# A gate and the input's statistics moved within a pass, a copy turned into a transfer, and segment sums as two f32r products

## The edit

The tiles of a pass gain an entry `ms`, one tile ahead of `mn`. VectorE takes the statistics of tile `ms` and normalises it in the second half of the pass, around and after `m_gate`, and GpSimd's part of them moves likewise. The gate of z is computed at the end of the pass before, behind `m_silu_bc`. The input for the residual is no longer copied by ScalarE from `x_in` but loaded again from memory by a transfer into `x_m`. GpSimd splits the context (`x_split`) ahead of the last multiplication of the probabilities instead of behind it. The segment sums are two products of f32r operands in one accumulation, for which GpSimd splits dt*A in a high and a low part and multiplies each with the mask.

```diff
@@
+            def load_xm(t):
+                after(sp, s["m_x1"], t)
...
+                sp.dma_start(x_m[:], x_t[t]).then_inc(s["xm_loaded"].sem, 16)
@@ sync body
-                if not isinstance(i, int) or i + 1 < TILES:
-                    load_x(i + 1)
+                if not isinstance(i, int) or i + 2 < TILES:
+                    load_x(i + 2)
+                if not isinstance(i, int) or i < TILES:
+                    load_xm(i)
@@ gpsimd
                 g.tensor_tensor(dts[:, 9, :], dts[:, 11, :], a_neg[:], ALU.mult).then_inc(s["m_dtA"].sem, 1)
+                after(pool, s["m_Rl"], t)
+                g.tensor_tensor(dtA_hi[:], dts[:, 11, :], a_neg[:], ALU.mult).then_inc(s["m_dAh"].sem, 1)
+                after(pool, s["m_dtA"], t + 1)
+                after(pool, s["m_dAh"], t + 1)
+                g.tensor_tensor(dtA_lo[:], dts[:, 9, :], dtA_hi[:].bitcast(F32), ALU.subtract).then_inc(s["m_dAl"].sem, 1)
@@
-                g.tensor_tensor(seg[:], bcast(causal[:, :].unsqueeze(1), [P, NHM, SEQ]),
-                                bcast(dts[:, 9, :].unsqueeze(2), [P, NHM, SEQ]), ALU.mult).then_inc(s["m_R"].sem, 1)
+                g.tensor_tensor(seg_hi[:], bcast(causal[:, :].unsqueeze(1), [P, NHM, SEQ]),
+                                bcast(dtA_hi[:].bitcast(F32).unsqueeze(2), [P, NHM, SEQ]), ALU.mult).then_inc(s["m_Rh"].sem, 1)
+                g.tensor_tensor(seg_lo[:], bcast(causal[:, :].unsqueeze(1), [P, NHM, SEQ]),
+                                bcast(dtA_lo[:].unsqueeze(2), [P, NHM, SEQ]), ALU.mult).then_inc(s["m_Rl"].sem, 1)
@@ gpsimd body
                 if f is not None:
                     f_norm(f)
-                if mn is not None:
-                    m_norm(mn)
+                if xa is not None:
+                    x_split(xa)
                 if xb is not None:
                     x_prob(xb, 0)
                     x_prob(xb, 1)
-                if xa is not None:
-                    x_split(xa)
...
                 if f is not None:
                     f_scales(f)
+                if ms is not None:
+                    m_norm(ms)
@@ scalar
-            def m_keep(t):
...
-                sc.copy(x_m[:], x_in[:]).then_inc(s["m_copy"].sem, 1)
@@ vector body
-                if m is not None:
-                    m_silu_z(m)
...
-                if mn is not None:
-                    m_stats(mn)
...
-                if mn is not None:
-                    m_norm(mn)
...
+                if ms is not None:
+                    m_spread(ms)
                 if m is not None:
                     m_gate(m)
+                if ms is not None:
+                    m_average(ms)
...
                 if xa is not None:
                     x_kv(xa)
+                if ms is not None:
+                    m_norm(ms)
...
                 if mn is not None:
                     m_silu_bc(mn)
+                    m_silu_z(mn)
@@ tensor
-                mm(M1[:, :], later[:], seg[:].rearrange("p h l -> p (h l)"), start=True, stop=True).then_inc(s["m_seg"].sem, 1)
+                mm(M1[:, :], later_r[:], seg_hi[:].rearrange("p h l -> p (h l)"), start=True, stop=False)
+                mm(M1[:, :], later_r[:], seg_lo[:].rearrange("p h l -> p (h l)"), start=False, stop=True).then_inc(s["m_seg"].sem, 1)
```

More of the change, by code:

```diff
@@ L124, in decoder_layer @@
         dts = sb("dts", [P, 12, NHM])
-        seg = sb("seg", [P, NHM, SEQ])
+        later_r = sb("later_r", [P, P], F32R)
+        dtA_hi = sb("dtA_hi", [P, NHM], F32R)
+        dtA_lo = sb("dtA_lo", [P, NHM])
+        seg_hi = sb("seg_hi", [P, NHM, SEQ], F32R)
+        seg_lo = sb("seg_lo", [P, NHM, SEQ], F32R)
         decay = sb("decay", [P, NHM, SEQ])
@@ L190, in decoder_layer @@
           w_in_l w_conv w_skip w_out_l w_small w_q_l w_attn w_kv w_gate_l w_up_l w_down_l
-          c_memset c_ident c_select c_consts p_exp p_scaled p_wout p_qk p_hi p_lo
+          c_memset c_ident c_select c_later c_consts p_exp p_scaled p_wout p_qk p_hi p_lo
           q_sum q_tot q_step q_bf q_t q_evac
-          m_copy m_stats+m_mean m_veps+m_rstd m_xn m_T m_xnT m_X2+m_Z+m_X1 m_tapb+m_tapa
-          m_raw+m_rl+m_nabs m_u m_up+m_rec+m_ratio m_log m_dt+m_dtA m_R m_seg m_E m_tz m_zs
+          xm_loaded m_stats+m_mean m_veps+m_rstd m_xn m_T m_xnT m_X2+m_Z+m_X1 m_tapb+m_tapa
+          m_raw+m_rl+m_nabs m_u m_up+m_rec+m_ratio m_log m_dt+m_dtA m_dAh+m_dAl m_Rh+m_Rl m_seg m_E m_tz m_zs
           m_tap m_convb+m_conva m_tb+m_ta m_bc+m_xs m_G m_Gm+m_Ma m_Xtr m_Xdt
@@ L227, in tiles @@
         def tiles(i):
-            return [i + 1 - k if 0 <= i + 1 - k < TILES else None for k in range(6)]
+            return [i + 2 - k if 0 <= i + 2 - k < TILES else None for k in range(7)]
         @block.sync
@@ L255, in load_x @@
                 sp.sem_inc(s["sp_waited"].sem, 1)
-                after(sp, s["m_copy"], t)
-                sp.sem_inc(s["sp_waited"].sem, 1)
                 count(sp, s["x_loaded"], t * 16)
@@ L260, in load_x @@
                 sp.dma_start(x_in[:], x_t[t]).then_inc(s["x_loaded"].sem, 16)
+            def load_xm(t):
+                after(sp, s["m_x1"], t)
+                sp.sem_inc(s["sp_waited"].sem, 1)
+                count(sp, s["xm_loaded"], t * 16)
+                sp.sem_inc(s["sp_waited"].sem, 1)
+                sp.dma_start(x_m[:], x_t[t]).then_inc(s["xm_loaded"].sem, 16)
             def load_ctx(t):
@@ L282, in body @@
                     store(i - 4)
+            load_x(1)
             body(0)
@@ L298, in _ @@
                 body(i)
-            with sp.Fori(5, TILES - 1) as i:
+            with sp.Fori(5, TILES - 2) as i:
                 body(i)
-            for i in range(TILES - 1, TILES + 4):
+            for i in range(TILES - 2, TILES + 4):
                 body(i)
@@ L377, in m_dt_log @@
                 g.tensor_tensor(dts[:, 9, :], dts[:, 11, :], a_neg[:], ALU.mult).then_inc(s["m_dtA"].sem, 1)
+                after(pool, s["m_Rl"], t)
[3 more added lines that the diff above has]
+                g.tensor_tensor(dtA_lo[:], dts[:, 9, :], dtA_hi[:].bitcast(F32), ALU.subtract).then_inc(s["m_dAl"].sem, 1)
             def m_decay_in(t):
-                after(pool, s["m_dtA"], t + 1)
+                after(pool, s["m_dAl"], t + 1)
                 after(pool, s["m_seg"], t)
-                g.tensor_tensor(seg[:], bcast(causal[:, :].unsqueeze(1), [P, NHM, SEQ]),
-                                bcast(dts[:, 9, :].unsqueeze(2), [P, NHM, SEQ]), ALU.mult).then_inc(s["m_R"].sem, 1)
+                g.tensor_tensor(seg_hi[:], bcast(causal[:, :].unsqueeze(1), [P, NHM, SEQ]),
+                                bcast(dtA_hi[:].bitcast(F32).unsqueeze(2), [P, NHM, SEQ]), ALU.mult).then_inc(s["m_Rh"].sem, 1)
+                g.tensor_tensor(seg_lo[:], bcast(causal[:, :].unsqueeze(1), [P, NHM, SEQ]),
+                                bcast(dtA_lo[:].unsqueeze(2), [P, NHM, SEQ]), ALU.mult).then_inc(s["m_Rl"].sem, 1)
             def m_rms(t):
@@ L456, in f_rms, with body @@
                 g.tensor_tensor(f_sc[:, 12:13], f_sc[:, 11:12], f_sc[:, 7:8], ALU.mult).then_inc(s["f_crr"].sem, 1)
-            def body(mn, m, xa, xb, f, fb, first=None):
+            def body(ms, mn, m, xa, xb, f, fb, first=None):
                 if m is not None:
@@ L492, in body @@
                     m_dt_log(mn)
+            m_norm(0)
             body(*tiles(-1))
@@ L514, in _ @@
                 body(*tiles(i))
-            with pool.Fori(5, TILES - 1) as i:
-                body(i + 1, i, i - 1, i - 2, i - 3, i - 4)
-            for i in range(TILES - 1, TILES + 4):
+            with pool.Fori(5, TILES - 2) as i:
+                body(i + 2, i + 1, i, i - 1, i - 2, i - 3, i - 4)
+            for i in range(TILES - 2, TILES + 4):
                 body(*tiles(i))
@@ L535, in w_turned @@
                     sc.copy(w[:, half * 1024:(half + 1) * 1024], (F0, F1)[half][:, :].bitcast(BF16)).then_inc(s["q_evac"].sem, 1)
-            def m_keep(t):
-                count(act, s["x_loaded"], t * 16 + 16)
-                act.sem_inc(s["a_waited"].sem, 1)
-                after(act, s["m_x1"], t)
-                sc.copy(x_m[:], x_in[:]).then_inc(s["m_copy"].sem, 1)
             def x_keep(t):
@@ L671, in f_hT_copy, with body @@
                 sc.copy(h_qT[:], F1[:, :].bitcast(BF16).rearrange("p (c n) -> p c n", c=FC)).then_inc(s["f_hT"].sem, 1)
-            def body(mn, m, xa, xb, f, fb):
-                if m is not None:
-                    m_keep(m)
+            def body(ms, mn, m, xa, xb, f, fb):
                 if fb is not None:
@@ L759, in _ @@
                 body(*tiles(i))
-            with act.Fori(5, TILES - 1) as i:
-                body(i + 1, i, i - 1, i - 2, i - 3, i - 4)
-            for i in range(TILES - 1, TILES + 4):
+            with act.Fori(5, TILES - 2) as i:
+                body(i + 2, i + 1, i, i - 1, i - 2, i - 3, i - 4)
+            for i in range(TILES - 2, TILES + 4):
                 body(*tiles(i))
```

(33 more changed lines are left out.)

## The program it belongs to

```python
x = x + mixer(layernorm(x))          # below
x = x + xattn(layernorm(x), ctx)     # q, k with RMS norm, softmax, Wo
x = x + ffn(layernorm(x))            # bit_linear gate, up, down

# mixer, sequence = one chunk of 64
zxbcdt = u @ W_in                    # z, xBC, dt
dt = softplus(dt + dt_bias)
xBC = silu(causal_conv(xBC, 4 taps) + conv_b)
A = -exp(A_log)
L = exp(segsum(A * dt))              # sums of A*dt over s < k <= l, per head
Y = einsum(C, B, L, x * dt) + x * D_param
y = Y * silu(z)                      # the gate of z
y = y * rsqrt(mean(y * y) + 1e-5) * norm_w
return y @ W_out
```

## Where the time went without the edit

| | before |
|---|---|
| median of 3 | 1336.02 us (1334.55 to 1340.02) |
| profiled execution | 1337.6 us, span 1335.2 us |
| PE busy | 1243.1 us (93%) |
| PEld busy | 1028.0 us (77%) |
| DVE busy | 1057.4 us (79%) |
| ACT busy | 711.7 us (53%) |
| POOL busy | 765.6 us (57%) |
| chain that ended last | PE 88%; DVE 3%; issue 3%; POOL 3%; ACT 2%; DMA 1% |

### One profiled run, no edit

One profiled execution on the slowest core, in us unless ns is written; L12 is line 12 of the kernel. 1 busy time (PEld: TensorE's weight loads), 2 busy tenths in 40 slices (PEclk: granted clock), 3 DMA queues, 4 the chain that ended last, 5 costly groups with the idle time before them and its releaser, 6 DMA issues.

```text
span 1335.2 us, 32010 instructions
## 1 busy us (share of the span) xinstructions
PE 1243.1 (93%) x10807; PEld 1028.0 (77%) x10807; DVE 1057.4 (79%) x2581; ACT 711.7 (53%) x1611; POOL 765.6 (57%) x1338
## 2 busy tenths in 40 slices
PE   2689999999999999999999999999999999999965
PEld 2568788887788888878888887887888778888743
DVE  3755888888888888888888888888888888888555
ACT  1345655555565555556655555565555556655432
POOL 2345556766565576656556655655576656556541
PEclk9689999999999999999999999999999999999986
DMA  5500000000000000000000000000000000000000
GB/s 189 172 5 5 10 13 13 13 12 8 4 12 12 12 12 12 12 4 8 12 12 12 12 12 4 8 12 12 12 12 12 8 4 12 12 12 9 5 5 8
DMA packets 25761, 24.37 MB, mean 18 GB/s; under 512 B 7168, under 2 KB 24064, under 8 KB 25472
## 3 DMA queue, kind: packets, MB, share of 16 engines
q1 hardware_dynamic: 23376, 20.79, 5.0%
q10 hardware_dynamic: 2352, 3.15, 0.7%
HBM read 19.74 MB, written 4.19 MB: 18 GB/s over the span
## 4 chain that ended last, share of the span: by engine, by line
PE 88%; DVE 3%; issue 3%; POOL 3%; ACT 2%; DMA 1%; SPq 0%; POOLq 0%; DVEq 0%; ACTq 0%
PE bank L1247 17%; PE bank L1337 16%; PE bank L1329 5%; PE bank L1307 5%; PE bank L1171 4%; PE bank L1180 4%; PE bank L1220 4%; PE bank L1143 2%; PE bank L1357 2%; PE bank L1210 2%; PE bank L1160 2%; PE bank L1362 2%; PE bank L1260 2%; PE bank L1144 2%; PE bank L1188 2%
## 5 line engine op out<-in xcount | busy, mean ns | idle before, releaser
L1247 PE MATMUL bank<-xcT,wq 128*128 128x128 f32 x2048 | 237.9, 277 | 2.3 <-ACT xcT L607 2.3
L1247 PEld LDWEIGHTS bank<-xcT,wq 128*128 128x128 f32 x2048 | 232.7, 193 | 7.1 <-issue 2.9
L1337 PE MATMUL bank<-wo,oT 128*128 128x256 f32 x1024 | 232.0, 380 | 0.0
L1337 PEld LDWEIGHTS bank<-wo,oT 128*128 128x128 f32 x1024 | 190.5, 191 | 23.8 <-issue 0.3
L813 DVE SCALAR_TENSOR_TENSOR xc<-bank,cw,xc 128x124 f32<-128x124 f32 (+2 forms) x576 | 163.5, 339 | 7.9 <-ACT xc L569 1.3
L389 POOL TENSOR_SCALAR ssy<-ssy 128x1 f32<-128x1 f32 x32 | 6.1, 190 | 263.1 <-DVE ssy L872 263.1
L622 ACT ACTIVATE qT<-bank,bqT 128x128 f32<-128x128 f32 x384 | 109.4, 368 | 51.8 <-PE bank L1247 51.5
L407 POOL TENSOR_TENSOR rq<-rq,minus_half 128x16 f32<-128x16 f32 x32 | 93.2, 2913 | 7.8 <-DVE rq L911 7.8
L967 DVE SCALAR_TENSOR_TENSOR h<-h,bank 128x512 f32<-128x512 f32 x64 | 43.9, 686 | 67.2 <-ACT h L661 67.2
L429 POOL TENSOR_TENSOR pr<-pr,mx 128x512 f32<-128x512 f32 x64 | 65.5, 1044 | 52.3 <-DVE mx L930 52.3
L419 POOL TENSOR_TENSOR pr<-pr,mask 128x512 f32<-128x512 f32 x64 | 83.5, 1326 | 16.4 <-DVE pr L918 16.4
(11 more groups left out here) (216 smaller groups left out, 3049.7 us busy)
## 6 DMA issues: line engine op xcount, KB each, us to landing
x_in<-in_x SPq DMA_DIRECT2D x32, 128.0 KB, 2.0
c_in<-in_ctx SPq DMA_DIRECT2D x32, 128.0 KB, 2.0
out<-x SPq DMA_DIRECT2D x32, 128.0 KB, 1.7
wq<-in_L_xattn_Wq SPq DMA_DIRECT2D x1, 2048.0 KB, 9.9
wo<-in_L_xattn_Wo SPq DMA_DIRECT2D x1, 2048.0 KB, 12.3
w_in<-in_L_attn_W_in SPq DMA_DIRECT2D x1, 1288.0 KB, 8.5
qT<-in_L_ffn_w_gate ACTq DMA_DIRECT2D x1, 1024.0 KB, 9.2
q<-in_L_ffn_w_up ACTq DMA_DIRECT2D x1, 1024.0 KB, 13.1
```

The costliest lines, as they stand in the source:

```text
L1247: last = mm(x_Qbank[g][:, (n % 4) * P:(n % 4 + 1) * P], wq[:, c, n * HD:(n + 1) * HD], xcT[:, c, :], start=(c == 0), stop=(c == DC - 1))
L1337: last = mm(X1[:, 0:D], oT[:, n, :, :], wo[:, n, :], start=(n == 0), stop=(n == NH - 1))
```

## Timing with the edit

| | before | after |
|---|---|---|
| median of 4 | 1335.35 us | 1314.32 us (1314.04 to 1318.78) |
| profiled execution | 1337.6 us, span 1335.2 us | 1314.49 us, span 1312.6 us |
| PE busy | 1243.1 us (93%) | 1227.9 us (94%) |
| DVE busy | 1057.4 us (79%) | 1041.2 us (79%) |
| ACT busy | 711.7 us (53%) | 691.1 us (53%) |

The account below looks back on a forecast made before the run. TensorE was taken to set the time, waiting for VectorE's masked decay ahead of the mixer's products. 32 passes times 0.69 + 0.1 - 0.05 us, about 24 us, less 1 us at the start, gave 1313 us (1302 to 1325).

Parts of the forecast that it names:

- TensorE's idle time ahead of the mixer's products: Steady passes: the mix's operand comes about a microsecond earlier, enough to close the whole 0.69 us TensorE waits for it.
- GpSimd traffic: First half of a pass: moving the context's split takes it away from the next input's normalisation; no size of its own.
- The gate of z and the statistics: VectorE, first half: the gate (0.68 us) overlapped other waits; the statistics leave with the normalisation (0.48 us), without separate size.
- The two f32r segment products: TensorE, second half: save about 0.4 us of its time, mostly hidden behind ScalarE's copies; 0.1 us counted.
- The second masked product on GpSimd: Ahead of the cross-attention's norm: 1.04 us and two small operations, with about that much room; nothing to 0.1 us counted.
- The rival that GpSimd delays each pass: Pass start: GpSimd's extra work delays norm and masking by a net 0.3 us, 1346 us; 0.04 given for slower.
- The steady sum: Gain in each of 32 passes: 0.69 + 0.1 - 0.05 us, about 24 us in all.
- The start: Start-up: may lose 1 to 3 us as large weight loads queue behind the third input's transfer; 1 us counted.

## Review

### Why the prediction was right

The forecast was 1313 us in a range of 1302 to 1325; the kernel took 1314.3 us, against 1335.4 before. Main cause: in the first half of a pass the mixer's masked decay is the last thing TensorE waits for, and the change took two things out of VectorE's chain ahead of it, the normalisation of the next input (0.48 us) and a collision of the feed-forward block's normalisation with GpSimd's split of the context (0.89 us beside it, 0.40 without). The chain from the activation of x to the masked decay fell from 5.42 to 4.53 us. With both put back, and all else of the change kept, a pass took 38.67 us; with the change a pass takes 37.80 us, and before it took 38.63. (That kernel took 1344.7 us in all, more than before, because its first cross-attention norm of the queries started 7.1 us later.)

- **TensorE's idle time ahead of the mixer's products would close.** Right in the main: it was 0.69 us a pass and is 0.18. With the segment sums put back to one float32 product it is 0.0. Put back by itself, the normalisation cost 0.32 us a pass (1327.8 us) and the split 0.07 (1320.1 us), together 0.87. Counted from the kernel with both put back, moving the normalisation alone gains 0.80 us and moving the split alone 0.55, because either one ends the collision: only with the normalisation ahead of it does the other one fall into the split's subtraction. The forecast named both, the second only as "GpSimd traffic".
- **The gate of z and the statistics.** The forecast said that the gate had overlapped other waits, and lumped the statistics with the normalisation. Right for the gate, and shown: with the gate and the statistics back in the first half a pass took the same 37.80 us (1317.0 us in all). The statistics gave nothing either.
- **The two f32r segment products would save 0.4 us of TensorE's time and show 0.1 of it.** Right: they saved 0.32 us (0.86 to 0.54), and one float32 product in their place cost 0.07 us a pass (1317.9 us). In the kernel before they gave nothing (1338.6 us against 1336.4), and TensorE's wait grew from 0.69 to 1.03 us.
- **The second masked product on GpSimd would fit.** Right in steady passes: from the scores to the turn of the normalised input TensorE took 4.72 us both before (712.21 to 716.93) and after (702.37 to 707.09). The rival that GpSimd delays each pass, 1346 us, did not occur.
- **The steady sum, 0.74 us a pass, was mis-sized.** It measured 0.83: 0.76 from what was moved, where the forecast had 0.69, and 0.07 from the segment products, where it had 0.1 less 0.05 for GpSimd. Why the moves gave 0.07 more than the idle time that they closed was not tried.
- **The start would lose 1 to 3 us, because the weight loads queue behind a transfer.** Wrong in reason and too small, all the more as the sum used only 1 us. The first cross-attention norm of the queries came 4.1 us later (88.12 against 84.00 us), while the load of the query weights was issued earlier (27.14 against 30.08 us) and landed as soon after its issue (9.4 us against 9.9). Most of the loss is tied to GpSimd's work for the segment sums: with one float32 product, and GpSimd's operations for it, that point came at 84.52 us. In the kernel before the same work cost only 1.4 us there, so it is not all of the account. VectorE also takes the second tile's statistics and normalisation ahead of the first tile's step size, which began at 25.04 us against 23.68; but it did so with the float32 product too (25.28 us), where the loss was 0.5 us. How the 4.1 us divide beyond that stays open.

That the total came so near is in part luck. The forecast had 23.7 us for the passes and 1 us for the start. The passes gave 25.0 us, 1.3 more; the start cost 4.1, 3.1 more; and 1.7 us for which the forecast had no term came from the last stretch, behind the last of these norms. The three errors nearly cancel. In the second 20 us of that stretch the granted clock was 0.92 against 0.78 before (0.91 against 0.96 in the first 20 us). Why it was higher is open, and differences of about 3 us between these kernels should not be read as the cost of a move: the kernels with one segment product and with the gate and statistics back had reached the last pass no later than the changed one, and the 3.5 and 2.7 us by which their medians are longer lie behind it.

### What to carry to other kernels

Look for the operations between the last wait that VectorE cannot avoid and the result that TensorE waits for; here only what left that stretch counted, and what filled a wait ahead of it was free. Look there also for an operation that takes twice the time of its like (0.89 us for 0.40): here a neighbour's instruction was in it, and moving the neighbour alone gained 0.55 us, more than the normalisation's own 0.48. Undo such moves together as well as one by one. Here the single costs of 0.32 and 0.07 us made 0.87 us together, so undoing only one by one would have hidden more than half of the gain; yet moving the normalisation alone would have given 0.80 of it.

### What was not expected of the hardware

The collision depends on a few tenths of a microsecond. The feed-forward block's normalisation took 0.89 us when it began within 0.02 us of the split's subtraction, 0.48 us when it began 0.34 us before the cast's end and was over 0.06 us after the subtraction's start, and 0.40 us away from both. GpSimd's cast took 0.86 us beside VectorE's activation of x and 0.40 us in its new place, so the move shortened GpSimd's work too.
